# Splitting the expert weights inside the second stage, and the first norm's apply on GpSimd

## The diff under test

The pieces and `split_weights` are gone. The second stage loads the raw weights of a tile (half the bytes) into one of two new buffers `raw_tile`; ScalarE copies each unit to fp32r and VectorE subtracts, one tile ahead of TensorE's use, each right after its silu or product of the unit. The first norm's apply moves from VectorE to GpSimd, split around other work. All engines' orders of the first stage, the assignment of PSUM banks in it, and TensorE's waits that restate what other engines have done are changed. The hardware loop now covers turns 7 to 31, and only 32 to 37 are written out.

```diff
-        raw_piece = sb("raw_piece", [P, PIECE])
-        split_piece = sb("split_piece", [P, PIECE_BLOCKS, 2, P], F32R)
+        raw_tile = [sb(f"raw_tile{n}", [P, BLOCKS, P]) for n in range(2)]
...
-        b_xT, b_q, b_k, b_v = bank[5], bank[1], bank[0], bank[6]
-        b_max, b_pv = (bank[7], bank[3]), (bank[4], bank[4])
-        b_heads, b_full, b_wo = bank[3], bank[7], bank[1]
-        b_n2T, b_router, b_rank = bank[0], bank[2], bank[5]
+        b_xT, b_q, b_k, b_v = bank[0], bank[3], bank[2], bank[4]
+        b_max, b_pv = (bank[7], bank[5]), (bank[5], bank[1])
+        b_heads, b_full, b_wo = bank[3], bank[0], bank[1]
+        b_n2T, b_router, b_rank = bank[5], bank[1], bank[2]
...
 SP
             def turn(t_):
-                load_x_again(t_ - 5)
-                store_shared(t_ - 6)
-                store_piece(t_ - 5)
-                load_piece(t_ - 4)
+                store_x1(t_ - 5)
+                load_x_again(t_ - 4)
                 load_ctx(t_ - 1)
                 load_x(t_)
-                store_x1(t_ - 5)
+                store_shared(t_ - 5)
+            def load_raw(tile, n, first=False):
+                expert = sp.value_load(expert_i[0:1, bass.ds(tile, 1)], min_val=0, max_val=EXPERTS)
+                for half in range(2):
+                    at, blocks = UNIT_AT[2 * half], UNIT_BLOCKS[2 * half] + UNIT_BLOCKS[2 * half + 1]
+                    if not first:
+                        sp.wait_ge(s["w_low_ready"], UNITS * (tile - 2) + 2 * half + 2)
+                    sp.dma_start(raw_tile[n][:, at:at + blocks, :].rearrange("p b c -> p (b c)"),
+                                 t["up_weights"][:, bass.ds(expert * (BLOCKS * P) + at * P, blocks * P)])\
+                      .then_inc(s[f"raw_loaded{n}_{half}"], 16)
...
 GpSimd
+            def norm1_apply(p, h):
+                if not live(p):
+                    return
+                need(pool, "xT_done", p)
+                need_apart(pool, "rstd1_done", p + 1)
+                pool.tensor_scalar(xn[:, h, :], x_in[:, h, :], mv1[:, h, 0:1], rstd1[:, h:h + 1], ALU.subtract, ALU.mult)\
+                    .then_inc(s["xn_done"], 1)
             def turn(t_):
-                scatter(t_ - 6, 1)
-                scatter(t_ - 6, 2)
-                scatter(t_ - 6, 3)
-                split_low(t_ - 4)
                 var1_of(t_)
                 rstd1_of(t_)
+                norm1_apply(t_, 0)
                 var2_of(t_ - 4)
                 fill_tokens(t_ - 5)
                 rstd2_of(t_ - 4)
                 norm2_apply(t_ - 4, 0)
                 norm2_apply(t_ - 4, 1)
+                norm1_apply(t_, 1)
                 scatter(t_ - 5, 0)
+                scatter(t_ - 5, 1)
+                scatter(t_ - 5, 2)
+                scatter(t_ - 5, 3)
...
 ScalarE
+            def unit_high(tile, n, u, loads):
+                act.wait_ge(s[f"raw_loaded{n}_{u // 2}"], 16 * loads)
+                if not (isinstance(tile, int) and tile < 2):
+                    act.wait_ge(s["unit_done"], UNITS * (tile - 2) + (u + 1))
+                blocks = slice(UNIT_AT[u], UNIT_AT[u] + UNIT_BLOCKS[u])
+                act.activation(w_tile[n][:, blocks, 0, :], raw_tile[n][:, blocks, :], ACT.Copy).then_inc(s["w_high_ready"], 1)
             def turn(t_):
...
-                split_high(t_ - 3)
...
             def tile_steps(k, j, last=False):
-                unit_silu(tile, 0)
-                unit_silu(tile, 1)
-                if not last:
-                    rowsT_high(tile + 1, 1 - n)
-                unit_silu(tile, 2)
-                unit_silu(tile, 3)
+                for u in range(UNITS):
+                    unit_silu(tile, u)
+                    if not last:
+                        unit_high(tile + 1, 1 - n, u, loads)
+                        if u == 1:
+                            rowsT_high(tile + 1, 1 - n)
...
 VectorE
+            def unit_low(tile, n, u):
+                dve.wait_ge(s["w_high_ready"], UNITS * tile + (u + 1))
+                blocks = slice(UNIT_AT[u], UNIT_AT[u] + UNIT_BLOCKS[u])
+                dve.tensor_tensor(w_tile[n][:, blocks, 1, :], raw_tile[n][:, blocks, :], w_tile[n][:, blocks, 0, :], ALU.subtract)\
+                   .then_inc(s["w_low_ready"], 1)
             def turn(t_):
-                max_of(t_ - 2, 0, 0)
...
-                max_of(t_ - 2, 0, 3)
...
-                norm1_apply(t_, 0)
-                norm1_apply(t_, 1)
+                max_of(t_ - 1, 0, 0)
...
+                max_of(t_ - 1, 0, 3)
+                exp_sum_of(t_ - 5)
+                part_sum_of(t_ - 5)
+                row_of_of(t_ - 5)
...
-                unit_product(tile, n, 0)
-                unit_product(tile, n, 1)
-                if not (static and tile == 0):
-                    weighted_of(tile - 1, 1 - n, (j + AHEAD - 1) % SLOTS, static and tile <= 2)
-                if not last:
-                    rowsT_low(tile + 1, 1 - n)
-                unit_product(tile, n, 2)
-                unit_product(tile, n, 3)
+                for u in range(UNITS):
+                    unit_product(tile, n, u)
+                    if not last:
+                        unit_low(tile + 1, 1 - n, u)
+                    if u == 1:
+                        if not (static and tile == 0):
+                            weighted_of(tile - 1, 1 - n, (j + AHEAD - 1) % SLOTS, static and tile <= 2)
+                        if not last:
+                            rowsT_low(tile + 1, 1 - n)
...
 TensorE
             def turn(t_):
-                maxT(t_ - 2, 0)
-                score_products(t_ - 2, 1)
-                shifted_products(t_ - 2, 0)
-                norm2T(t_ - 5)
-                queries(t_ - 1)
-                router(t_ - 5)
-                maxT(t_ - 2, 1)
-                keys(t_ - 1)
-                shifted_products(t_ - 2, 1)
-                o_heads(t_ - 3)
-                project(t_ - 4)
-                attend(t_ - 2, 0, 0)
-                attend(t_ - 2, 0, 1)
-                score_products(t_ - 1, 0)
-                inputsT(t_)
-                values(t_ - 1)
-                rank(t_ - 5)
-                o_full(t_ - 3)
-                attend(t_ - 2, 1, 0)
-                attend(t_ - 2, 1, 1)
+                keys(t_ - 1)
+                maxT(t_ - 2, 1)
+                queries(t_ - 1)
+                shifted_products(t_ - 2, 1)
+                o_heads(t_ - 3)
+                project(t_ - 4)
+                score_products(t_ - 1, 0)
+                values(t_ - 1)
+                attend(t_ - 2, 0, 0)
+                attend(t_ - 2, 0, 1)
+                attend(t_ - 2, 1, 0)
+                o_full(t_ - 3)
+                rank(t_ - 5)
+                attend(t_ - 2, 1, 1)
+                maxT(t_ - 1, 0)
+                norm2T(t_ - 4)
+                score_products(t_ - 1, 1)
+                shifted_products(t_ - 1, 0)
+                inputsT(t_)
+                router(t_ - 4)
...
-            with pe.Fori(FIRST, PIECES) as n:
-                turn(n)
-            for n in range(PIECES, PAIRS + DEEP):
+            with pe.Fori(FIRST, PAIRS) as n:
+                turn(n)
+            for n in range(PAIRS, PAIRS + DEEP):
                 turn(n)
...
-                unit_of(tile, n, 0, loads)
-                unit_of(tile, n, 1, loads)
+                unit_of(tile, n, 0)
+                unit_of(tile, n, 1)
```

More of the change, by code:

```diff
@@ L57 @@
 SLOTS = 4
+HIGHS_AT, LOWS_AT = PAIRS + 1, PAIRS + 4
 TURNS_B = (TILES_B - AHEAD) // SLOTS
@@ L210, in build @@
             "rank_done", "row_of_done", "next_row_done", "pick_rows_done", "rows_f_done", "rows_ready",
-            "rows_filled", "tokens_filled", "scattered", "high_ready", "low_ready", "split_stored",
+            "rows_filled", "tokens_filled", "scattered",
             "heads_ready", "tails_ready", "tails_stored", "zeros_stored", "tags_stored", "table_step", "tables_ready",
             *(f"rows_loaded{slot}" for slot in range(SLOTS)), "rowsT_done", "x_high_ready", "x_low_ready",
-            *(f"unit_loaded{n}_{u}" for n in range(2) for u in range(UNITS)), "unit_done", "unit_silu", "unit_product",
+            *(f"raw_loaded{n}_{half}" for n in range(2) for half in range(2)), "w_high_ready", "w_low_ready", "unit_done", "unit_silu", "unit_product",
             "y_tile_done", "y_tile_read", "added")}
@@ L282, in turn, with load_rows, tile_loads @@
             def turn(t_):
-                load_x_again(t_ - 5)
-                store_shared(t_ - 6)
-                store_piece(t_ - 5)
-                load_piece(t_ - 4)
+                store_x1(t_ - 5)
+                load_x_again(t_ - 4)
                 load_ctx(t_ - 1)
                 load_x(t_)
-                store_x1(t_ - 5)
+                store_shared(t_ - 5)
+            def load_rows(tile, slot, first=False):
+                if not first:
+                    sp.wait_ge(s["added"], 32 * (tile - (SLOTS - 1)))
```

(125 more changed lines are left out.)

131 lines of the change are left out of this document (39 added, 92 removed).

## What the kernel has to compute

```python
def layernorm(x): return (x - mean(x)) / sqrt(var(x) + 1e-5)

q = heads(layernorm(x) @ Wq + bq); k = heads(ctx @ Wk + bk); v = heads(ctx @ Wv + bv)
x = x + merge(softmax(q @ k.T / sqrt(8)) @ v) @ Wo + bo

n = layernorm(x)
def swiglu(n, gate_up, down):            # inner width 938
    g, u = split(n @ gate_up.T, 2)
    return (silu(g) * u) @ down.T
out = swiglu(n, shared_gate_up, shared_down)
top_p, sel = top_k(softmax(n @ gate_weight.T), 2)
cw = one_hot(sel) * (top_p / sum(top_p))
for e in range(8):
    out = out + cw[e] * swiglu(n, experts_gate_up[e], experts_down[e])
x = x + out
```

## Baseline

| what | value |
| --- | --- |
| time, median of 3 runs | 1498.38 us (1497.53 to 1500.36) |
| the profiled execution: its own time, and its span | 1501.84 us, 1500.0 us |
| mean granted TensorE clock | 0.971 |
| busy share of the span: PE, PEld, DVE, ACT, POOL | 91%, 85%, 53%, 42%, 41% |
| first product of the second stage starts at | 527.4 us |
| DMA moved | 293.69 MB |

### Its profile

One profiled execution on the slowest core, in us unless ns is written; L12 is line 12 of the kernel. 1 busy time (PEld: TensorE's weight loads), 2 busy tenths in 40 slices (PEclk: granted clock), 3 DMA queues, 4 the chain that ended last, 5 costly groups with the idle time before them and its releaser, 6 DMA issues.

```text
span 1500.0 us, 45683 instructions
## 1 busy us (share of the span) xinstructions
PE 1368.7 (91%) x14603; PEld 1279.0 (85%) x14604; DVE 789.6 (53%) x2225; ACT 625.7 (42%) x1387; POOL 607.8 (41%) x592
## 2 busy tenths in 40 slices
PE   5889857988988398999999999999999999999996
PEld 4767646766766388999999999999999999999996
DVE  4688957888886433444444444444443444444442
ACT  3776655767665222333333333333333333333331
POOL 0266645666664522333333333333333333333333
PEclk9999988999999689999999999999999999999998
DMA  1345564444445157777888788777777777777784
GB/s 50 101 150 178 161 114 135 129 143 132 130 129 175 53 154 223 227 238 235 249 249 249 234 244 254 246 240 238 238 233 243 240 241 246 245 240 251 233 258 105
DMA packets 189971, 293.69 MB, mean 196 GB/s; under 512 B 25823, under 2 KB 127962, under 8 KB 189914
## 3 DMA queue, kind: packets, MB, share of 16 engines
q1 hardware_dynamic: 156154, 270.91, 54.3%
q0 software_dynamic: 33760, 22.04, 9.8%
HBM read 242.65 MB, written 50.30 MB: 195 GB/s over the span
## 4 chain that ended last, share of the span: by engine, by line
PE 59%; DMA 3%; issue 2%; POOL 1%; SPq 1%; DVE 1%; POOLq 0%; ACT 0%; ACTq 0%; DVEq 0%
PE bank L1020 58%; DMA out_rows<-weighted,rows_in 2%; PE bank L1334 1%; DMA w_tile<-split_weights 1%; POOL routed_rows L434 1%; DMA routed_rows<-rows,rows_i 0%; SPq L358 0%; SPq L359 0%; POOLq L78 0%; POOL out_rows L480 0%; POOL xn L415 0%; POOL rstd L406 0%; SPq L320 0%; SPq L324 0%; DVE weighted L988 0%
## 5 line engine op out<-in xcount | busy, mean ns | idle before, releaser
L1020 PE MATMUL bank<-x_high,w_tile 128*128 128x256 f32 x3090 | 572.0, 287 | 14.4 <-DMA w_tile<-split_weights 7.9
L480 POOL DMA_INDIRECT out_rows<-weighted,rows_in x206 | 320.7, 1557 | 645.2 <-DVE weighted L988 341.3
L1020 PEld LDWEIGHTS bank<-x_high,w_tile 128*128 128x128 f32 x3090 | 482.5, 193 | 15.9 <-issue 15.0
L1020 PE MATMUL bank<-x_low,w_tile 128*128 128x256 f32 x1545 | 438.2, 284 | 0.0
L1020 PE MATMUL bank<-down_weights,hidden_unit 128*128 x3296 | 384.9, 275 | 1.7 <-DVE hidden_unit L976 1.7
L1020 PEld LDWEIGHTS bank<-down_weights,hidden_unit 128*128 128x128 f32 x3296 | 377.2, 192 | 1.9 <-issue 1.9
L973 DVE TENSOR_TENSOR hidden_unit<-bank,silu_unit 128x512 f32<-128x512 f32 x309 | 213.8, 692 | 271.1 <-ACT silu_unit L637 271.1
L637 ACT ACTIVATE silu_unit<-bank 128x512 f32<-128x512 f32 x309 | 184.5, 597 | 284.4 <-PE bank L1020 284.4
L1020 PEld LDWEIGHTS bank<-x_low,w_tile 128*128 128x128 f32 x1545 | 297.0, 192 | 0.0
L988 DVE TENSOR_SCALAR weighted<-bank,rows_in 128x128 f32<-128x128 f32 x206 | 62.8, 347 | 243.3 <-PE bank L1020 130.5
L645 ACT ACTIVATE x_high<-bank 128x256 fp32r<-128x256 f32 x103 | 39.6, 385 | 322.6 <-PE bank L1334 322.6
(11 more groups left out here) (111 smaller groups left out, 1292.7 us busy)
## 6 DMA issues: line engine op xcount, KB each, us to landing
w_tile<-split_weights SPq DMA_DIRECT2D x309, 512.0 KB, 5.0
w_tile<-split_weights SPq DMA_DIRECT2D x103, 384.0 KB, 4.3
split_weights<-split_piece SPq DMA_DIRECT2D x27, 640.0 KB, 3.2
rows_in<-routed_rows SPq DMA_DIRECT2D x103, 130.0 KB, 2.3
raw_piece<-in_up_pieces SPq DMA_DIRECT2D x27, 320.0 KB, 3.7
x_in<-in_x SPq DMA_DIRECT2D x32, 128.0 KB
x_again<-in_x SPq DMA_DIRECT2D x32, 128.0 KB
out_rows<-x SPq DMA_DIRECT2D x32, 128.0 KB
```

The costliest lines, as they stand in the source:

```text
L480: pool.indirect_dma_start(out[:, :], bass.IndirectOffsetOnAxis(rows_in[slot][:, half, AT_TOKEN:].bitcast(I32), 0), weighted[n][half][:], N ...
L1020: return pe.matmul(o_, l_, r_, start=start, stop=stop)
```

## A guess before measuring

TensorE was taken as the limit: 11.8 us a turn in the first stage once VectorE is relieved, and its unchanged work in the second. Terms of 22 and 12 us made about 33 off: 1498 - 33 + 3 = 1468 us, likely 1446 to 1495.

## Timing with the edit

Faster: a run takes 1.1% less time than it did.

The changed kernel takes 1482.58 us (median, 1481.87 to 1483.66), beside 1499.37 us for the kernel before on the same chip: a ratio of 0.9887, 95% interval 0.9869 to 0.9905, that is 16.8 us less. The profiled executions have spans of 1480.1 and 1500.0 us.

What follows compares the result with a forecast made beforehand.

Steps and rivals of the forecast that it cites:

- The picks were held up by GpSimd: First stage: picks take 2.26 us, ending with GpSimd's weight subtraction, but 0.19 us without it; removing it saves VectorE 2.07 us.
- I expect turns of 12.3 us, 1.1 us less in the loop, 22 us: First stage: VectorE falls to about 9.3 us, TensorE's 11.8 us is the floor; 20 loop turns shorten from 13.4 us.
- Written-out turns join the loop, 12 us: First stage: written-out turns are slower, 14.8 us; five join the loop at 2.5 us each, 12 us off.
- the forecast's two terms for the first stage, 34 us: First stage: 22 us from shorter loop turns and 12 us from written-out turns joining the loop; together about 33 us off.
- nearly hidden: Second stage: VectorE gains about 2.6 us a tile, to 6.5 of some 9.3; 3 us added for queued products.
- The rival: Second stage: products wait behind VectorE's subtractions, TensorE 0.6 us late in 103 tiles, 62 us, time 1527 us; slower: 0.09.
- The norm's apply: First stage: moving the apply off VectorE takes 2 x 0.343 = 0.69 us from its turn.

## Looking back

### Why the gain was about half of what was forecast

**What sets the time.** A turn, in what follows, is the distance in time from one pair's `picks`, a VectorE instruction of the router, to the next pair's. The gain of 16.8 us (1499.37 to 1482.58) is what is left of a larger one. Splitting the weights in the second stage alone, in the first stage's old orders, gives 36.0 us (1496.79 to 1460.79). With the longer hardware loop and SyncE's new order as well the gain is 45.2 us (1496.79 to 1451.62), of which 9.9 us come with SyncE's order (from 1461.48, one time). The rest of the change, the new orders and banks of the other engines and the norm's apply on GpSimd, takes some 28 us back (45.2 less 16.8; 31.0 between the two times themselves, which come from different groups of runs). The main cause is one step of TensorE's new order: moved alone, in the kernel with the split alone, it made the turn 13.76 us where it was 12.75, and left 7.9 us of the gain of 36.0 (1499.95 to 1492.10).

**The picks were held up by GpSimd: right, and it sat on TensorE's path.** The forecast read an instruction of VectorE that took 2.26 us next to GpSimd's subtraction, and 0.19 us without it, as held up. After the change it takes 0.19 us. With an idle subtraction on constant buffers put back into the kernel with the split alone, it took 2.27 us again, TensorE's wait for the residual was back at 1.45 us, and the turn went from 12.75 to 14.09 us. That collision is the whole of the split's worth in a turn. The Trainium skill, "SBUF — State Buffer", section "SBUF: two separate sides", says that VectorE with two inputs in SBUF and GpSimd reading SBUF exclude each other for a whole instruction; the trace agrees, with ends 0.06 us apart.

**"I expect turns of 12.3 us, 1.1 us less in the loop, 22 us": this step failed twice.** First, the turn before was 14.09 us and not 13.4; the distance of one instruction's starts tells it, a count of turns in 80 us does not. By the same count TensorE's work, 70.43 us in 80, was put at 11.8 us a turn. It is 12.4, more than the turn that was forecast. Second, the sum took the engines' busy time as the floor and asked nothing of the new orders. The relief was real: in the old orders the turn fell by 1.34 us, to 12.75. In the new ones it fell by 0.28, to 13.81, while TensorE's work stayed at 12.3 us. In 20 turns that is some 6 us and not 22.

**What took it back.** In the old order TensorE does 1.08 us of attention products between the output projection and the next score products. In the new order the score products follow the projection at once, and they need two things that were just begun: ScalarE's four copies to `k_ab`, the keys (1.9 us), which wait for the products ahead of the projection, and VectorE's residual, whose bank the scores overwrite. Moving those attention products behind the score products, and nothing else, in the kernel with the split alone grew TensorE's wait there from 0.30 to 1.32 us and the turn from 12.75 to 13.76 us, close to the new orders' 13.81. The new orders could not simply be cured by shortening one input: with the copies cut to half of their columns the wait stayed at 1.1 us and was then for the residual. With the projection cut by two matmuls as well, the turn was 13.73 us, as the residual stood in VectorE's order behind work that waits for TensorE's transposes. Whether the attention products moved ahead in the new orders would bring 12.75 there was not tried. In the new banks they write one that ScalarE must first read, and it does so behind the `k_ab` copies. So what the banks' new places cost by themselves is open.

**"Written-out turns join the loop, 12 us": too large.** The forecast took one distance of 14.8 us, less its own 12.3 for a steady turn, for each of five. That distance is not one of the five that join. These took 73.55 us in the kernel before, 3.1 us more than five of its steady turns. With the split alone, the loop's extension took 1.4 us off these five, the second stage started 3.4 us earlier and the time did not visibly move (1461.48, one time, beside 1460.79).

**A gain that the forecast didn't have.** SyncE spends about 16 us on issuing stores of tags and zeros. Before, the residual's input was issued right behind them and came 18.6 us late; in SyncE's new order it is issued a turn ahead. That gave 9.9 us of time by itself, and is most of why the total still landed near half of the forecast. This is luck: the forecast's two terms for the first stage, 34 us, gave less than 10.

**The second stage: nearly hidden, as forecast.** The forecast put VectorE's extra work at 2.6 us a tile, at a cost of 3 us in all. The work measured 266 us in 103 tiles, 2.6 each, but the stage took 2.8 us less and not 3 more, 969.8 instead of 972.6. The rival, products queueing behind subtractions for 62 us, did not come about: from 600 to 1400 us TensorE was busy throughout.

**The norm's apply.** The forecast took 0.69 us of VectorE off the turn for it. With the apply back on VectorE the changed kernel took 1482.41 us and its turn 13.90 instead of 13.81. The Trainium skill, "Perfetto Trace Analysis", section "Optimizing Scalar/DVE Operations", warns that moving work between VectorE and GpSimd might not help, as they share a read port. Here the move did not help either: TensorE's wait for `k_ab` was 1.1 us a turn with the apply on either engine. Whether the port had a part in it, no run shows.

### What to carry to other kernels

In a software pipeline with one buffer per step, look behind each engine's busy time for the wait that closes the cycle, and for what other work fills the time until the input is there: 1.08 us of attention products in the right place were worth 1.01 us in each turn. When a change frees an engine and rewrites the orders in one go, run the freeing alone first. When a wait is shortened and only changes its name, a second one ended with it or just behind it, and the cycle may run through neither of them.

### What the runs showed of the hardware that was not expected

- A VectorE instruction of 32 columns with two inputs in SBUF took 2.26 us instead of 0.19 when a GpSimd subtraction of 640 columns (1.56 us) ran beside it, and its recorded start lay 0.64 us ahead of the subtraction's. The order of the recorded starts did not tell who was held up; the common end did.
- GpSimd's indirect DMAs did not do that. The same VectorE instruction took 0.19 us inside one of 0.96 us in the written-out turns of the kernel before (at 457.27 us, the DMA from 456.70 on). The weight subtraction of the second stage took 541 ns for 384 columns on average from 600 to 1400 us, and 0.54 us in this place, inside an indirect DMA:

```profile
803.85 1.66 POOL L458 DMA_INDIRECT out_rows<-weighted,rows_in  x1 [0.30 <-issue]
...
804.73 0.54 DVE L858 TENSOR_TENSOR w_tile<-raw_tile,w_tile 128x384 fp32r<-128x384 f32 x1
```

- The bytes of a transfer did not tell how long SyncE takes to issue it. After the change, four tag stores of 16 KB each took 9.1 us to issue, where a load of 128 KB took 0.4 us:

```profile
205.75 9.11 SPq L312 DMA_DIRECT2D routed_rows<-in_shared_tags  x4
...
222.49 0.40 SPq L238 DMA_DIRECT2D x_again<-in_x  x1
```

- The stall behind those stores also cost clock. In the kernel before TensorE was busy 0.85 us of the 10 from 210 us on and not at all from 220 to 230; the granted clock was 0.77 and then 0.50, the lower of its two levels (1.2 GHz), and 0.70 in the next 10 us, where TensorE worked again for 9.04.
